# Four sets of score stacks, wider copy rows, and V copied by ScalarE in an attention, expert and selection kernel

### Which function is being tuned?

```python
x = x + _L0_xattn_ref(_layernorm(x), ctx_1024, mask, ...)   # cross attention, self attention, FFN
x = x + _L0_ffn_ref(_layernorm(x), ...)                     # 7 experts and one no-op, top 2 of 8
x = x + _L1_xattn_ref(_layernorm(x), ctx_1024, ctx_1024, ...)  # second attention, no mask
x = x + _L1_ffn_ref(x, ...)                                 # FFN on the top half of the tokens
...
def _mha(x, ctx, mask, qw, qb, kw, kb, vw, vb):
    q = _split_heads(x @ qw + qb)
    k = _split_heads(ctx @ kw + kb)
    v = _split_heads(ctx @ vw + vb)
    scores = jnp.einsum('bqhd,bkhd->bhqk', q, k) / np.sqrt(D // H)
    if mask is not None:
        scores = scores + mask
    probs = jax.nn.softmax(scores, axis=-1)
    out = jnp.einsum('bhqk,bkhd->bqhd', probs, v)
    return out.reshape(x.shape[0], x.shape[1], D)
...
def _self_output(h, residual, w, b, g, be):
    h = h @ w + b
    h = h + residual
    ...
```

### Which lines change?

Items 0 to 11 go through four sets of stacks; the fourth lies over the FFN's first weights, whose loads move behind item 11, and the FFN's second weights are loaded earlier than those. The columns of the q and k weights are permuted, so that a copy into a stack reads 64 partitions with 2 KB in each instead of 128 with 1 KB. The mask rows are issued ahead of the key copies, and the two rows of maxima in one DMA. V is copied out of PSUM by ScalarE without its bias; the bias goes through the output weight once per layer and is added to the bias row of the output. Some places in the order of the engines move.

```diff
 NSET = 3
+VSET = 3
...
-        kst, qst = stacks[0::2], stacks[1::2]
+        _, kst3, qst3 = overlay([("fill_s", [P, 18432]), ("kst3", KS, F32R), ("qst3", KS, F32R)])
+        kst, qst = stacks[0::2] + [kst3], stacks[1::2] + [qst3]
...
+        SET = [n % 4 for n in range(12)] + [0, 1, 2, 0] + [n % 3 for n in range(NA, 3 * B)]
+
+        def users(n):
+
+            return [i for i in range(n + 1) if SET[i] == SET[n]]
+
         def used(n):
 
-            return n // NSET + 1
+            return len(users(n))
+
+        def last_user(n):
+
+            return users(n)[-2] if used(n) > 1 else None
...
+        R_OUT = (R_CO, R_SO, R_SV + R_LO)
...
-        T_CHUNK = [6 + 9 * i for i in range(8)] + [STEP * B + 30 + 9 * i for i in range(4)] + [T_E0 + 5 + 3 * i for i in range(4)]
+        T_CHUNK = [6 + 9 * i for i in range(4)] + [STEP * B + 18.5 + 5 * i for i in range(4)] + [STEP * B + 43 + 6 * i for i in range(4)] + [T_E0 + 5 + 3 * i for i in range(4)]
...
-                def stack(n, which):
-                    j = n % NSET
+                def stack(n, which, halves=(0, 1)):
+                    j = SET[n]
                     dst = qst[j] if which == "q" else kst[j]
-                    for s in range(2):
+                    for s in halves:
                         for c in range(3):
-                            sp.dma_start(dst[64 * s + DH * c:64 * s + DH * (c + 1), :, :].bitcast(F32), PARTS[which][c][:, s, :].bitcast(F32)).then_inc(sm[f"stk_{which}{j}"], 16)
+                            sp.dma_start(dst[64 * s + DH * c:64 * s + DH * (c + 1), :, :].bitcast(F32), PARTS[which][c][64 * s:64 * s + 64, :, :].bitcast(F32)).then_inc(sm[f"stk_{which}{j}"], 16)
 
                 def stack_k(n):
-                    j = n % NSET
+                    j = SET[n]
                     yield kv_start(n) - 6.7 if n else -9
-                    if n >= NA + NSET or NSET <= n < NA:
-                        sp.wait_ge(sm["st_ps"], HG * (n - NSET + 1))
+                    if n >= NA + NSET or 4 <= n < NA:
+                        sp.wait_ge(sm["st_ps"], HG * (last_user(n) + 1))
                     elif n >= NA:
                         sp.wait_ge(sm["kst_one"], n - NA + 1)
                     elif n:
@@ -417,33 +437,42 @@
                         sp.wait_ge(sm["init_d"], 2)
                     sp.wait_ge(sm["k_split"], n + 1)
                     stack(n, "k")
-                    if n < B + NSET:
-                        if n < B:
-                            sp.wait_ge(sm["mask_out"], 32)
-                        else:
-                            sp.wait_ge(sm["mask_zero"], 16)
-                        src = mask_dram[n] if n < B else mask_dram[B]
-                        for s in range(2):
-                            sp.dma_start(kst[j][64 * s + MASK_ROW:64 * s + MASK_ROW + 2, :, :].bitcast(F32), src).then_inc(sm[f"mask_ld{j}"], 16)
+
+                def stack_mask(n):
+                    j = SET[n]
+                    yield start_of(n) - 8.5 if n > 1 else -5 - n
+                    if n >= 4:
+                        sp.wait_ge(sm["st_ps"], HG * (last_user(n) + 1))
+                    elif n:
+                        sp.wait_ge(sm["init_p"], 2 * n)
+                    else:
+                        sp.wait_ge(sm["init_d"], 2)
+                    if n < B:
+                        sp.wait_ge(sm["mask_out"], 32)
+                    else:
+                        sp.wait_ge(sm["mask_zero"], 16)
+                    for s in range(2):
+                        sp.dma_start(kst[j][64 * s + MASK_ROW:64 * s + MASK_ROW + 2, :, :].bitcast(F32), mask_dram[min(n, B)]).then_inc(sm[f"mask_ld{j}"], 16)
 
                 def stack_q(n):
-                    j, t0 = n % NSET, start_of(n)
-                    yield t0 - 6.8
+                    j, t0 = SET[n], start_of(n)
+                    yield t0 - (8.3 if n and n - (last_user(n) or -9) > 3 else 6.8)
                     sp.wait_ge(sm["q_split"], n + 1)
-                    if n >= NA + NSET or NSET <= n < NA:
-                        sp.wait_ge(sm["st_ps"], HG * (n - NSET + 1))
+                    if n >= NA + NSET or 4 <= n < NA:
+                        sp.wait_ge(sm["st_ps"], HG * (last_user(n) + 1))
                     elif n >= NA:
                         sp.wait_ge(sm["kst_one"], n - NA + 1)
                     elif n:
                         sp.wait_ge(sm["init_p"], 2 * n)
                     else:
                         sp.wait_ge(sm["init_d"], 2)
-                    stack(n, "q")
+                    stack(n, "q", (0,))
+                    yield t0 - 6.8
+                    stack(n, "q", (1,))
                     yield t0 + (8.1 if lead(n) else 8.9)
                     sp.wait_ge(sm["m_row"], n + 1)
-                    for s in range(2):
-                        r = 64 * s + max_row(n)
-                        sp.dma_start(qst[j][r:r + 1, :, :].bitcast(F32), m_hi[HG * s:HG * (s + 1), :].bitcast(F32)).then_inc(sm[f"stk_m{j}"], 16)
+                    r = max_row(n)
+                    sp.dma_start(qst[j][r:r + 65:64, :, :].bitcast(F32), m_hi[:].bitcast(F32)).then_inc(sm[f"stk_m{j}"], 16)
 
                 def expert_weights(e):
...
+                def out_bias(a):
+                    yield BIAS_AT[a]
+                    if a == 0:
+                        pe.wait_ge(sm["w0_lo"], 4)
+                        pe.wait_ge(sm["cols_s"], 48)
+                        pe.wait_ge(sm["k_split"], 1)
+                    elif a == 1:
+                        pe.wait_ge(sm["w_lo_s"], 4)
+                        pe.wait_ge(sm["res_s"], 3)
+                    else:
+                        pe.wait_ge(sm["w_lo_s"], NCHUNK)
+                        pe.wait_ge(sm["y_ready"], NE - 1)
+                    for i in range(2 * KD):
+                        k, half_w = i // 2, W[a][3][i % 2]
+                        last = pe.matmul(bias_bank(a), cols[:, 6 + a, k:k + 1].to_broadcast([P, P]), half_w[:, k, :].bitcast(F32),
+                                         start=(i == 0), stop=(i == 2 * KD - 1))
+                    last.then_inc(sm["bo_ps"], 1)
...
+                def values(n):
+                    yield kv_start(n) - (4.15 if n not in (NA, NA + 1) else 4.35)
+                    j = n % VSET
+                    act.wait_ge(sm["v_ps"], n + 1)
+                    if n >= VSET:
+                        act.wait_ge(sm["pv_ps"], 4 * (n - VSET + 1))
+                    else:
+                        act.wait_ge(sm["vext_s"], n + 1)
+                    act.activation(vext[j][:, :, :, 0:DH], G[1].rearrange("p (t h d) -> p t h d", t=TB, d=DH), ACT.Copy).then_inc(sm["v_ready"], 1)
...
-                    for j in range(NSET):
+                    for j in range(4):
                         yield -14 + 8 * j
-                        gp.memset(vext[j][:], 1.0).then_inc(sm["vext_s"], 1)
+                        if j < VSET:
+                            gp.memset(vext[j][:], 1.0).then_inc(sm["vext_s"], 1)
                         if j:
...
-                    yield t0 + (29.8 if n < end_of(n) - 2 else 26.4)
+                    yield t0 + (28.8 if n < end_of(n) - 2 else 26.4)
...
+                        if i == 4:
+                            gp.wait_ge(sm["op_ps"], B)
                         if i == 8:
-                            gp.wait_ge(sm["op_ps"], B)
+                            gp.wait_ge(sm["st_ps"], HG * 12)
...
-                def values(n):
-                    yield kv_start(n) - 4.35
-                    j = n % NSET
-                    dve.wait_ge(sm["v_ps"], n + 1)
-                    if n == 0:
-                        dve.wait_ge(sm["rowsA_ld"], 16)
-                    if n == B:
-                        dve.wait_ge(sm["small_ld"], 80)
-                    if n == NA:
-                        dve.wait_ge(sm["rowsC_ld"], 16)
-                    if n >= NSET:
-                        dve.wait_ge(sm["pv_ps"], 4 * (n - NSET + 1))
-                    else:
-                        dve.wait_ge(sm["vext_s"], n + 1)
-                    for t in range(TB):
-                        last = dve.tensor_tensor(vext[j][:, t, :, 0:DH], G[1][:, t * D:(t + 1) * D].rearrange("p (h d) -> p h d", d=DH),
-                                                 rows[:, R_SV if layer(n) else R_CV, :].rearrange("p (h d) -> p h d", d=DH), ALU.add)
-                    last.then_inc(sm["v_ready"], 1)
+                def out_bias(a):
+
+                    yield BIAS_AT[a] + 1.2
+                    dve.wait_ge(sm["bo_ps"], a + 1)
+                    dve.wait_ge(sm[("rowsA_ld", "small_ld", "rowsC_ld")[a]], (16, 80, 16)[a])
+                    row = rows[:, R_OUT[a], :]
+                    dve.tensor_tensor(row, bias_bank(a), row, ALU.add).then_inc(sm["bo_s"], 1)
...
-        return w.reshape(-1, 2, HG, DH).transpose(0, 1, 3, 2).reshape(w.shape)
+        return w.reshape(-1, 2, HG // 2, 2, DH).transpose(0, 3, 1, 4, 2).reshape(w.shape)
 
     def head_col_bias(v):
```

(55 more changed lines are left out.)

35 lines of the change are left out of this document (17 added, 18 removed).

### Where does the old version spend its time?

The page is one execution under the profiler, slowest core; times in us unless marked ns, Lnnn a source line. Parts: engine busy times, 40 slices in busy tenths (PEclk is TensorE's granted clock), DMA queues, the critical chain, the costliest instruction groups (busy, mean ns, idle before and its releaser), DMA issues.

```text
span 924.9 us, 16921 instructions
## 1 busy us (share of the span) xinstructions
PE 772.4 (84%) x6582; PEld 627.4 (68%) x6582; DVE 574.9 (62%) x1216; ACT 412.8 (45%) x679; POOL 393.5 (43%) x379
## 2 busy tenths in 40 slices
PE   5578999999999878999953999971568999779897
PEld 4455777777777656999852888861445667548896
DVE  6556887888888753778883013104667998745332
ACT  3135666666667666564510211110134666554232
POOL 8733375344344553636444220008864354123200
PEclk9669999999999999999985999995579999989999
DMA  8975778887788502301053543522885856500011
GB/s 186 175 103 90 125 107 116 119 115 97 98 123 107 84 3 92 115 2 41 18 197 102 176 145 58 120 68 68 137 118 71 123 82 88 54 1 8 16 35 35
DMA packets 77116, 83.72 MB, mean 91 GB/s; under 512 B 8910, under 2 KB 72397, under 8 KB 76992
## 3 DMA queue, kind: packets, MB, share of 16 engines
q1 hardware_dynamic: 73786, 76.44, 47.3%
q0 software_dynamic: 3072, 6.04, 2.8%
q10 hardware_dynamic: 178, 0.16, 0.1%
HBM read 36.70 MB, written 10.11 MB: 51 GB/s over the span
## 4 chain that ended last, share of the span: by engine, by line
PE 56%; DVE 15%; DMA 10%; SPq 7%; issue 5%; POOL 4%; ACT 3%; POOLq 0%; DVEq 0%; ACTq 0%
PE ps L185 7%; DVE nmax L1241 6%; PE ps L187 6%; PE ps L186 6%; PE ps L561 6%; SPq L405 6%; PE ps L720 6%; PE ps L734 5%; DMA kst<-mask_dram 5%; PE ps L623 4%; PE ps L583 3%; PE ps L773 3%; PE ps L783 3%; PE ps L209 3%; DMA qst<-q_parts 2%
## 5 line engine op out<-in xcount | busy, mean ns | idle before, releaser
L1241 DVE TENSOR_REDUCE nmax<-ps 128x4 f32<-128x1024 f32 x192 | 234.5, 1223 | 90.2 <-PE ps L561 88.5
L856 ACT ACTIVATE prob<-ps 128x1024 f32<-128x1024 f32 x192 | 196.3, 1023 | 77.3 <-PE ps L583 74.7
L1012 POOL TENSOR_TENSOR rstd<-var,half 128x2 f32<-128x2 f32 x56 | 44.9, 801 | 286.4 <-DVE var L1181 216.9
L561 PE MATMUL ps<-kst,qst 50*128 50x256 f32 (+1 forms) x768 | 100.6, 344 | 44.7 <-DVE nmax L1241 28.8
L561 PEld LDWEIGHTS ps<-kst,qst 50*128 50x128 f32 (+1 forms) x768 | 61.1, 197 | 90.7 <-DVE nmax L1241 57.9
L623 PE MATMUL ps<-prob,vext 128*32 128x256 f32 x1536 | 107.9, 400 | 0.6 <-ACT oext L869 0.6
L583 PE MATMUL ps<-qst,kst 51*128 51x256 f32 (+1 forms) x768 | 82.2, 292 | 16.6 <-ACT prob L856 10.1
L583 PEld LDWEIGHTS ps<-qst,kst 51*128 51x128 f32 (+1 forms) x768 | 61.2, 192 | 23.5 <-ACT prob L856 14.2
L1101 POOL DMA_INDIRECT gat<-moe_out,slu x32 | 35.7, 1116 | 72.4 <-DMA moe_out<-vext 63.8
L623 PEld LDWEIGHTS ps<-prob,vext 128*32 128x32 f32 x1536 | 41.3, 112 | 32.4 <-issue 4.3
L1020 POOL TENSOR_SCALAR hres<-xres,mv,rstd 128x256 f32<-128x256 f32 x48 | 59.2, 1240 | 2.6
(11 more groups left out here) (209 smaller groups left out, 2029.4 us busy)
## 6 DMA issues: line engine op xcount, KB each, us to landing
kst<-k_parts SPq DMA_DIRECT2D x144, 128.0 KB, 6.6
qst<-q_parts SPq DMA_DIRECT2D x144, 128.0 KB, 4.7
e_in<-in_ein SPq DMA_DIRECT2D x5, 1024.0 KB, 5.0
e_out<-in_eout SPq DMA_DIRECT2D x5, 1024.0 KB, 8.8
ctx_raw<-in_ctxT SPq DMA_DIRECT2D x16, 256.0 KB, 6.3
ew_in<-in_ein SPq DMA_DIRECT2D x2, 1024.0 KB, 5.9
ew_out<-in_eout SPq DMA_DIRECT2D x2, 1024.0 KB, 8.9
out<-xres SPq DMA_DIRECT2D x8, 256.0 KB, 2.1
```

The lines of the kernel that those rows point to most:

```text
L561: last = pe.matmul(score_pair(n, p)[:, 512 * s + S * t:512 * s + S * (t + 1)], qst[j][a:b, p, t * P:(t + 1) * P], kst[j][a:b, p, :], start ...
L856: act.activation(probs[p % 4][:].rearrange("p i t s -> p (i t s)"), T_PS, ACT.Exp).then_inc(sm["exp_done"], 1)
L1241: dve.tensor_reduce(nmax[n % 2][:, :, :, p].rearrange("p t s -> p s t"), score_pair(n, p).rearrange("p (s t k) -> p s t k", s=2, t=TB), AX ...
```

### What were the times without the change?

| | before |
|---|---|
| median of three runs | 928.17 us |
| the profiled execution | 926.6 us, span 924.9 us |
| mean granted TensorE clock, share of full | 0.918 |
| PE busy | 772.4 us (84%) |
| DVE busy | 574.9 us (62%) |
| ACT busy | 412.8 us (45%) |
| POOL busy | 393.5 us (43%) |
| DMA queue q1 | 73786 packets, 76.44 MB, 47.3% of 16 engines |

### What happened to the run time?

Change in run time: -1.2%.

The changed kernel took 914.93 us in the median (914.38 to 916.68, four runs) against 930.0 us of the kernel before in the same comparison; the ratio is 0.9876 (95% interval 0.9837 to 0.9915). In a later comparison it took 916.31 us against 927.22 us (ten and 25 runs), ratio 0.9911 (0.9878 to 0.9944). Of all runs told of here one, of the kernel before (932.98 us), counts as slow, and the ratios and mean times leave it out. The profiled execution took 916.68 us with a span of 914.9 us, 10.0 us less than before.

The account below looks back on a forecast made before the run. TensorE was taken to nearly bound the two stages where most of the change acts, leaving only its idle time to win. Gains of 6 + 3 + 4 = 13 us, with under 2 us of costs, led to 915 us, range 902 to 926.

Parts of the forecast that it names:

- What bounds the stage: TensorE nearly bounds cross and self layer and second attention; only its idle 5.5, 4.5 and 18.4 us there can be won.
- The cross layer: Cross layer: mask rows issued before the key copies, into a set free an item earlier, save about 6 us.
- Shorter landing by wider rows: Key stack: copies in half as many pieces may shorten the 7.0 us landing, which would remove self-layer waits, about 3 us.
- The bias products: Three small bias products and two more fills at the start cost under 2 us between them, on engines that wait there.
- The self layer: Self layer: if the landing shrinks, waits for key copies go, perhaps 3 of 4.5 us idle per 100, about 3 us.
- The second attention: Nearly all in the second attention: one ScalarE copy replaces two V adds of 414 ns per item on VectorE, 4 us.
- strongest way to the other side: V copy delays ScalarE's exponentials; later FFN weight chunks block SyncE's queue and GpSimd in self layer: 934 us; slower 0.07.

### Why was the prediction right, and where its sum was not?

The prediction was 915 us with a range of 902 to 926; 914.93 us were measured, and 916.31 us in a later comparison. (Items 0 to 7 are the cross layer, 8 to 15 the self layer, 16 to 23 the second attention; "items 2 to 8" is the time from the first exponential of item 2 to that of item 8, and so for the others.) The time came out right in part by luck: the sum had 13 us in the cross layer, the self layer and the second attention, and the profiles show 3 to 5 us there. The main cause of the gain is a shorter loop through SyncE's queue in the cross layer: with the whole old feed of the stacks put back, items 2 to 8 took 4.0 us more, and the kernel took 921.14 us instead of 916.31. The second cause is moves in the order of the engines together with the V copy, 2.1 us in items 19 and 20 alone. The self layer gave some of it back, and about 3 us more, by an estimate below, go with a higher granted clock, which the prediction did not count.

**What bounds the stage: right.** The prediction said that TensorE nearly bounds the attention stages, so that only its idle time can be won. In the cross layer TensorE went from 94.46 to 99.57 busy us in 100, and every variant that kept enough of the new feed came to the same 18.2 to 18.4 us per item there, but for item 4. The Trainium skill, "Perfetto Trace Analysis", section "Identifying the Most-Contended Engine", warns that matmul busy time is no good measure of the distance to TensorE's peak. That does not go against it: 99.57% marks here the end of what this schedule of matmuls can gain, and the weight loads were busy 75.15 us in the same 100.

**The cross layer: gain half as large, and not from the mask rows alone.** The prediction took the waits for mask rows off the path by issuing these rows first, for 6 us. Items 2 to 8 went from 114.2 to 111.2 us, 3.0 us. The main cause of that gain is that a closed loop through SyncE's queue became shorter than TensorE's work. In the kernel before, the copies for the next item stood behind the row of maxima of the item before, which TensorE transposes only behind the first scores of the running item: in the item that starts at 172.42 us the way from its first scores through the maxima's two DMAs, twelve copies, two mask DMAs and a landing of 7.72 us to the next item's first scores took 19.53 us, against some 18.2 us of TensorE work. The mask rows were the last in the queue, and one part of the loop among several. With the fourth set, the 2 KB rows or the mask order undone one at a time, items 2 to 8 stayed at 111.1 to 111.3 us; with these and the single DMA of the maxima undone together they took 115.2 us, and the time was 921.14 us against 916.31. Moved alone in the kernel before, the mask rows took 2.7 us out of these items, while the time, 926.0 against 927.22 us, did not differ measurably. So the predicted step works, at less than half of its 6 us, and the other parts of the feed do the same work a second time.

**Shorter landing by wider rows: not needed for it.** The landing did fall from 7.0 to 5.5 us, but with the copies in 1 KB rows again, and the rest of the change kept, it was 5.5 us as well. With 2 KB rows and all twelve copies in one run again (three sets throughout) it was 5.7 us, so either spreading the copies or widening them may be enough; that the rows shorten it by themselves was not shown.

**The bias products: on the path, not beside it.** V is now copied without its bias, which goes through the output weight in a few small matmuls per layer. The prediction put these products on engines that wait anyway, under 2 us for all three. One of them stands in front of a saturated TensorE. In the kernel after, the chain has, inside item 4:

```profile
138.13 1.73 PE ps L560 x8
```

Item 4 took 19.97 us where its neighbours took 18.22. Without these 1.75 us the six items would have taken an estimated 109.5 us, 18.24 each against 19.03 before: by that the feed was worth 4.8 us, of which the bias took a third back.

**The self layer: a loss instead of 3 us.** Up to item 12 it gained 0.4 us, then the stretch from item 12 to the last exponential of item 15 went from 65.3 to 69.1 us (67.8 in the second profile of the same kernel). A piece of the chain of the kernel after, and TensorE's wait for key copies in 296 to 325 us:

```profile
308.01 8.18 DMA kst<-k_parts
```

```profile
PE ps L608 <- DMA kst<-k_parts: 2.6, 1, 2.6
```

The same of the kernel before, in 296 to 330 us:

```profile
313.51 6.63 DMA kst<-k_parts
```

```profile
PE ps L561 <- DMA kst<-k_parts: 1.3, 1, 1.3
```

The fourth set lies over the FFN's first weights and serves only up to item 11, so item 15 takes the set of item 12, three items before it, and all its copies go behind the maxima as in the old loop. That is why nothing is won here; it is not why something is lost, as the kernel before gives item 15 the same set. Two things differ. The key copies landed 8.18 us after the last of them was issued, at 316.2 us, and TensorE stood for 2.6 us; before it was 6.63 and 1.3 us. And the granted clock then was 0.5 (1.2 of 2.4 GHz) for 3.4 us, and in the first of the two profiles once more for 3.4 us at 341.0 us, while in the kernel before it was full through the whole stretch. Neither needs the fourth set: with the whole old feed put back the wait was 3.1 us, and the stretch took 74.7 us with 16 us of it at 0.5; the kernel before with just its mask rows moved waited 1.5 us, had 3.4 us at 0.5 and took 67.0 us. Variants whose clock stayed low longer lost more (with 1 KB rows 75.9 us, 24 us of it at 0.5). What makes the landing longer was not tried by itself. It was 7.8 to 8.5 us in every variant that loads FFN weights later, as the kernel after does, with one such load queued right behind these key copies, and 6.6 and 6.9 us in the two kernels that do not. The prediction's strongest way to the other side named these later loads as one of the things that could eat the whole 13 us.

**The second attention: the size right, the cause half right.** The prediction counted 4 us there, for the V copy. It measured 3.2 us from item 16 to item 23, and 3.9 us in the second profile; these stretches hold some us at a granted clock of 0.5, and items 19 and 20 hold none. But V is the smaller part. Items 19 and 20 went from 38.5 to 36.4 us; with V back on VectorE they took 37.3, with the query transposes, row statistics and normalizations at their old places in the order of the engines 37.8, with both 38.6, and with the whole old feed 36.4. So these moves were worth 1.4 us and the V copy 0.9, and undone together they give back all of the 2.1 us. These moves are part of the change, and the prediction did not price them; which wait of TensorE they end was not followed.

**What stays open.** The medians differ by 11 to 15 us, while cross layer, self layer and second attention account for 3 to 5 us in the profiled executions. The rest lies in the start, in FFN and experts and in the end, whose lengths moved by several us between profiles with the stretches of lower clock. Undoing the feed cost 4.8 us by medians, undoing order and V 2.3 us, but undoing the order alone 5.7 us, more than with V; the last two ran on another chip than the 916.31 us of the kernel after, and the intervals overlap, so the medians do not divide the gain. The granted clock of the single runs tells more. Over the 141 runs for which it is on record, a run with 0.01 more mean clock than others of its kernel was some 4 us shorter. The later comparison has mean times of 927.3 us before and 917.8 after, 9.4 us apart, at mean clocks of 0.919 and 0.926. By these figures, an estimate, some 3 us of that go with the clock, and 6.7 us (give or take 0.9, one standard error) stay at equal clock. On the same chip, and by the same estimate, the kernel with the whole old feed is 2.8 us faster than the kernel before (give or take 1.0), so the feed carries about 4 of the 6.7 us, as in items 2 to 8, and the mask rows alone save 2.3 us (give or take 0.8). Why the kernel after gets more of the full clock was not shown.

### What carries over to other kernels?

When DMAs share one in-order queue with a row that can be made only after the running item has started, add up the loop from that start through the queue and the landing to the next item's start, and compare it with the busiest engine's work per item: the last wait in the chain names the last in the queue, which is one part of the loop and not all of it (19.53 us here, of which the mask DMAs issue for 0.74). When the loop is only a little too long, several parts of a change can each be enough, so undo them together before calling any of them useless. And once an engine is full, work that was moved to it costs its whole length (1.73 us here). When the times of single runs differ by as much as the gain, compare them at equal granted clock.

### What did the runs show of the hardware that was not expected?

An SBUF to SBUF copy of 128 KB took SyncE 604 ns to issue in 128 pieces of 1 KB and 598 ns in 64 of 2 KB, and what goes into the key stack landed after 5.5 us in the median in both, with the copies spread. With twelve copies in one run it landed after 6.4 to 7.0 us in 1 KB pieces and after 5.7 us in 2 KB pieces, in kernels that differ in other things as well. At the same place of the kernel, TensorE's wait of 2.4 to 3.0 us for key copies was followed at once by a granted clock of 0.5 (1.2 of 2.4 GHz) for 3.4 us in the kernel after, while with V on VectorE 17 us at 0.5 began some 9 us behind the landing, with TensorE at work for part of the time between; with 1 KB pieces both came, 3.4 us at once and 17 us some 10 us later. This moved single profiles by more than some parts of the change were worth.
